# A delta-rule attention stage: L sent to DRAM before its diagonal is set, and two of four solution tiles transposed from a copy

## The chip, the cores and the metric

The kernel runs on one core of one Trainium2 chip. The metric is the device time of one execution in microseconds (us); the comparison is by the median of several runs.

## What is computed

The reference is a small hybrid network on 32 sequences of 256 tokens of 128 features: a gated delta-rule attention layer, a feed-forward layer, a state-space layer over all tokens, and the feed-forward layer again, each on a layer norm and with a residual. The change is in the first of them, whose core is a scan over the tokens:

```python
q, k, v = x @ Wq + bq, x @ Wk + bk, x @ Wv + bv
k = k / max(norm(k), 1e-12)
alpha, beta, gate = sigmoid(x @ Wa + ba), sigmoid(x @ Wb + bb), sigmoid(x @ Wg + bg)
def step(S, ins):
    trans = a_t * (I - b_t * k_t k_t^T)
    S = S @ trans + b_t * v_t k_t^T
    o = (q_t @ S) * g_t
y = o @ Wo + bo
```

The kernel does not scan. For each tile of 128 tokens it forms a triangular matrix L from the products of the keys, the decays and beta, and inverts it; the inverse, applied to the values, gives in one step what the recurrence would have written to the state.

## The kernel before

The tokens make 64 tiles of 128; four tiles (two sequences) are a group, so there are 16 groups. The attention runs as a software pipeline written out by hand, 19 halves long (`in_order`, with `half_args`). Half h begins group h (`b`: keys, norms, decays, L), does the leaf substitution for group h-1 (`s`), the larger blocks of the inversion for group h-2 (`i`), ends group h-3 (`e`: values, queries, output, residual), and prepares the layer norm of group h+1 (`nxt`). Every engine has its own `attention_half` (GpSimd line 550, ScalarE 715, VectorE 987, TensorE 1447) and SP has `leaves_half` (464). Each engine runs its instructions in the order written; between engines stand semaphores, and `done(n)` is the count that belongs to group n.

The inversion starts with the 16x16 blocks on the diagonal of each tile (the leaves), 32 of them in a group. [...] For one group:

- VectorE writes L into the tile `LT` (`gated`, line 982, its second use in a half, called where `LTraw_done` is counted).
- GpSimd sets the diagonal of LT to one, in place, with an affine_select (line 572, the last GpSimd instruction of a half; it waits for `LTraw_done` and counts `LT_done`).
- SP waits for `LT_done` and sends the four tiles to `LT_dram` (line 473, counted by `LT_out`); when they have landed it loads the leaves as 32 rows of 256 into `leafV` (line 484, counted by `leaf_in`).
- In the next half GpSimd does the substitution in place (`leaf_steps`, lines 543 and 547): 14 steps of a product and a subtraction, each waiting for the one before by `leaf_step`. Steps 1 to 3 stand ahead of kinv, the inverse norm of the keys of the group that begins (line 566); steps 4 to 14 behind it.
- VectorE turns the result into `leafR` (line 1062, two times the identity minus V); SP writes it to `R_dram` (line 469), and loads whole tiles back as `Rm` (line 479).
- In the half after that VectorE transposes Rm to Tm (line 1007), and TensorE and VectorE go on with blocks of 32, 64 and 128 (line 1436 multiplies by L, line 1443 by the inverse so far).

In SP's queue the order of a half is: R_dram of group h-1, LT_dram of group h, Rm of group h-1, leafV of group h. In GpSimd's it is: x plus the output bias for the group that ends (line 556, `xb`), var_eps and rstd of the next layer norm (lines 523 and 526), leaf steps 1 to 3, kinv, leaf steps 4 to 14, affine_select.

VectorE's part of a half begins with the statistics of the next layer norm (`mv`, line 942), the key and gate biases, the shift (line 949, which waits for rstd), the transposition to Tm (1007), the value bias (1010), the norm of the keys (1015 and 1017, which kinv waits for), the corrected second values v1 (1022), and kn, the keys times kinv (1032).

Ahead of the ending products TensorE computes, for the first tile of each of the two sequences, the transposed inverse times the values. ScalarE copies it to `w0tok` (half its columns per sequence); TensorE uses it for the correction of the second tiles (line 1485, off-diagonal part of L), which gives v1. Then line 1497 computes for all four tiles `WT`, the values times the inverse with tokens along the free side:

```python
pe.wait_ge(v1_done, done(n))
pe.wait_ge(og_done, done(n - 1))
for t in range(GROUP_TILES):
    last = mm(end_bank[2][:, cols(t)], vtok[k % 2][:, cols(t)], Rm[k % 2][:, cols(t)], start=True, stop=True)
last.then_inc(WT_mm, 1)
```

For the first tiles of the sequences (t = 0 and 2) WT is the transpose of what `w0tok` holds.

Of the kernel before, what the change touches and what calls it, by code (L numbers as in the profile page):

```python
# [14 lines left out]
GROUP_TILES = 4  # L15
# [4 lines left out]
BATCHES = GROUP // SEQ  # L20
# [50 lines left out]
def build(nc, x_in, Wq, bq, Wk, bk, Wv, bv, Wa, ba, Wb, bb, Wg, bg, Wo, bo,  # L71
# [7 lines left out]
    with ctx:  # L79
# [200 lines left out]

        GROUPS = PAIRS * STREAMS
        TILE_LEAF = LEAF * P + LEAF
        LEAF_STEPS = 2 * (LEAF - 2)

        def group_at(n):

# [120 lines left out]
        def _(sp):  # L407
# [56 lines left out]
            def leaves_half(b, s, i, e, nxt):  # L464

                if s is not None:
                    n, k = s
                    sp.wait_ge(leaf_done, done(n))
                    sp.dma_start(dram_leaves(R_dram[k % 2]), leaf_grid(leafR[k % 2][:, :])).then_inc(R_out, 16)
                if b is not None:  # L470
                    n, k = b
                    sp.wait_ge(LT_done, done(n))
                    sp.dma_start(dram_tiles(LT_dram[k % 2]), tile4(LT[k][:, 0:GROUP])).then_inc(LT_out, 16)
                if s is not None:
                    n, k = s
                    sp.wait_ge(WT_mm, done(n - 2))
                    sp.wait_ge(T_done, done(n - 2))
                    sp.wait_ge(R_out, landed(n))
                    sp.dma_start(tile4(Rm[k % 2]), dram_tiles(R_dram[k % 2])).then_inc(R_in, 16)
                if b is not None:  # L480
                    n, k = b
                    sp.wait_ge(LT_out, landed(n))
                    sp.wait_ge(leaf_done, done(n - 2))
                    sp.dma_start(leaf_grid(leafV[k % 2][:, :]), dram_leaves(LT_dram[k % 2])).then_inc(leaf_in, 16)
# [28 lines left out]
        def _(pool):  # L513
# [18 lines left out]
            def leaf_steps(n, k, first, last):  # L532

                V = leaf_grid(leafV[k % 2][:, :])
                for s in range(first, last):
                    below = LEAF - 1 - s
                    prod = leaf_tmp[:, 0:s * below].rearrange("r (c t) -> r c t", t=below)
                    at = LEAF_STEPS * n + 2 * (s - 1)
                    if s == 1:
                        pool.wait_ge(leaf_in, landed(n))  # L540
                    if at > 0:
                        pool.wait_ge(leaf_step, at)
                    nc.gpsimd.tensor_tensor(prod, V[:, s:s + 1, s + 1:LEAF].broadcast_to([leaf_rows, s, below]),  # L543
                                            V[:, 0:s, s:s + 1].broadcast_to([leaf_rows, s, below]),
                                            ALU.mult).then_inc(leaf_step, 1)
                    pool.wait_ge(leaf_step, at + 1)
                    nc.gpsimd.tensor_tensor(V[:, 0:s, s + 1:LEAF], V[:, 0:s, s + 1:LEAF], prod,  # L547
                                            ALU.subtract).then_inc(leaf_step, 1)

            def attention_half(b, s, i, e, nxt):  # L550

                if e is not None:
                    n, k = e
                    pool.wait_ge(xb_done, done(n - 2))
                    pool.wait_ge(x_done, done(n - 2))
                    nc.gpsimd.tensor_tensor(tile4(xb[k % 2]), tile4(x_all[:, at_cols(n)]),
                                            bo_row[:, :].unsqueeze(1).broadcast_to([P, GROUP_TILES, P]),
                                            ALU.add).then_inc(xb_done, 1)
                if nxt is not None:
                    ln_rstd_of(*nxt)  # L560
                if s is not None:
                    leaf_steps(*s, 1, 4)
                if b is not None:
                    n, k = b
                    pool.wait_ge(kmax_done, done(n))
                    nc.gpsimd.tensor_tensor(kinv[k % 2], kss[k % 2], half_neg[:, :], ALU.pow).then_inc(kinv_done, 1)
                if s is not None:
                    leaf_steps(*s, 4, LEAF - 1)
                if b is not None:
                    n, k = b  # L570
                    pool.wait_ge(LTraw_done, done(n))
                    nc.gpsimd.affine_select(out=tile4(LT[k][:, 0:GROUP]), in_=tile4(LT[k][:, 0:GROUP]),
                                            compare_op=ALU.not_equal, fill=1.0, base=0,
                                            pattern=[[0, GROUP_TILES], [-1, P]], channel_multiplier=1).then_inc(LT_done, 1)
# [836 lines left out]
        def _(pe):  # L1411
# [35 lines left out]
            def attention_half(b, s, i, e, nxt):  # L1447
# [43 lines left out]
                    times_M(n, k, 4, Z4_mm)  # L1491
                if e is not None:
                    n, k = e
                    pe.wait_ge(v1_done, done(n))
                    pe.wait_ge(og_done, done(n - 1))
                    for t in range(GROUP_TILES):
                        last = mm(end_bank[2][:, cols(t)], vtok[k % 2][:, cols(t)], Rm[k % 2][:, cols(t)], start=True, stop=True)
                    last.then_inc(WT_mm, 1)
                if i is not None:
# [359 lines left out]
```

## Time and profile before

| | |
|---|---|
| median of 3 runs | 910.78 us (908.26 to 913.4) |
| the profiled execution, its own time | 906.47 us |
| span of the profile (first to last instruction) | 904.7 us |
| busy share of the span | PE 89%, PE weight load 65%, DVE 70%, ACT 59%, POOL 52% |
| mean granted TensorE clock | 0.956 of full speed |
| chain that ended last, by engine | PE 56%, POOL 14%, issue 12%, DVE 7%, DMA 7% |
| DMAs of L to DRAM | 16 of 256 KB, median 2.4 us from issue to landing |
| DMAs of the leaves back | 16 of 32 KB, median 2.6 us |

Busy shares are means over stages with different limits. The attention stage fills about the first 345 us; the feed-forward and state-space stages follow. PE is TensorE, PEld its weight loads, DVE VectorE, ACT ScalarE, POOL GpSimd, and SPq the queue of SP; a line such as L572 is line 572 of the kernel. `arena` is one large tile from which LT, kn, kinv and many others are cut, and `ff` another, which holds Rm, Tm and WT.

### The profile page before, as it was taken

The page shows a single profiled execution, that of the slowest core. Times are in us where ns is not written, and L with a number is a line of the kernel's source. Part 1 is how long each engine was busy: PE and PEld are TensorE (multiplying, and loading weights), DVE is VectorE, ACT ScalarE, POOL GpSimd, SP SyncE. Part 2 cuts the span into 40 slices and gives each one's busy share as a digit, 9 for nine tenths or more (in the row PEclk, how much of TensorE's full clock was granted, in tenths as well). Part 3 has the DMA queues.
Part 4 walks back from the last instruction along what each step waited for, and adds up shares of the span by engine and source line. Part 5 has one row for each costly group of instructions (what it writes and reads, how often), then busy time and mean ns, then how long its engine had stood idle before and what let it go on. Part 6 is the DMA issues. An engine that isn't in the chain of part 4 may idle for free.

```text
span 904.7 us, 16757 instructions
## 1 busy us (share of the span) xinstructions
PE 804.1 (89%) x5274; PEld 588.5 (65%) x5274; DVE 631.1 (70%) x1758; ACT 531.3 (59%) x1037; POOL 469.3 (52%) x803
## 2 busy tenths in 40 slices
PE   1379999999999887999748899999999999969997
PEld 1268888888888664777634465655655555547776
DVE  1357787777787536777665778888878766547775
ACT  2225434433443335777445778888887878647775
POOL 0366666676677401222232489769769866832221
PEclk9979999999999899999856999999999999979999
DMA  7412111111211100000000000000000000001111
GB/s 213 106 28 51 30 27 40 41 28 28 54 27 28 33 9 0 1 0 0 1 1 7 0 2 8 1 1 1 8 1 2 8 1 1 1 1 47 46 46 48
DMA packets 57734, 22.02 MB, mean 24 GB/s; under 512 B 20960, under 2 KB 57312, under 8 KB 57664
## 3 DMA queue, kind: packets, MB, share of 16 engines
q1 hardware_dynamic: 57664, 21.13, 9.1%
q8 instruction: 38, 0.62, 0.3%
q14 instruction: 32, 0.26, 0.1%
HBM read 11.49 MB, written 9.63 MB: 23 GB/s over the span
## 4 chain that ended last, share of the span: by engine, by line
PE 56%; POOL 14%; issue 12%; DVE 7%; DMA 7%; ACT 1%; SPq 0%; POOLq 0%; ACTq 0%; DVEq 0%
PE bank L1619 10%; PE bank L1681 6%; POOL leafV L547 5%; PE bank L1708 4%; POOL leaf_tmp L543 4%; PE bank L1599 4%; PE bank L1598 4%; PE bank L1800 3%; PE bank L1685 3%; PE bank L1722 3%; PE bank L1695 3%; DMA leafV<-LT_dram 2%; PE bank L1694 2%; DMA LT_dram<-arena 2%; PE bank L1716 2%
## 5 line engine op out<-in xcount | busy, mean ns | idle before, releaser
L1306 DVE SCALAR_TENSOR_TENSOR arena<-bank,convw_sb,arena 128x510 f32<-128x510 f32 (+2 forms) x192 | 142.6, 745 | 38.7 <-ACT arena L824 33.9
L523 POOL TENSOR_TENSOR var_eps<-mv,eps_cols 128x4 f32<-128x4 f32 x66 | 14.0, 212 | 276.7 <-DVE mv L928 164.7
L600 POOL TENSOR_TENSOR arena<-arena 128x768 f32<-128x768 f32 x64 | 114.9, 1816 | 12.9 <-ACT arena L851 12.7
L1619 PEld LDWEIGHTS bank<-downT,ff 128*128 128x128 f32 x768 | 89.5, 192 | 8.7 <-DVE ff L1127 6.3
L1619 PE MATMUL bank<-downT,ff 128*128 128x128 f32 x768 | 91.3, 275 | 2.2 <-DVE ff L1127 2.1
L793 ACT ACTIVATE ff<-bank 128x512 f32<-128x512 f32 x96 | 56.8, 592 | 56.7 <-PE bank L1599 56.7
L706 ACT ACTIVATE xn<-x_all,shift,rstd 128x128 f32<-128x128 f32 x136 | 55.6, 480 | 36.1 <-DVE shift L949 36.1
L1681 PE MATMUL bank<-xnT,win_sb 128*128 128x512 f32 x128 | 72.5, 651 | 3.1 <-DVE arena L1306 3.1
L845 ACT ACTIVATE arena<-bank 128x384 f32<-128x384 f32 x128 | 60.1, 491 | 22.0 <-PE bank L1697 21.6
L713 ACT ACTIVATE ff<-bank 128x256 f32<-128x256 f32 (+2 forms) x80 | 34.0, 425 | 66.2 <-PE bank L1443 37.6
L543 POOL TENSOR_TENSOR leaf_tmp<-leafV 32x14 f32<-32x14 f32 (+6 forms) x224 | 56.0, 250 | 32.3 <-DMA leafV<-LT_dram 16.9
L547 POOL TENSOR_TENSOR leafV<-leafV,leaf_tmp 32x14 f32<-32x14 f32 (+6 forms) x224 | 62.4, 279 | 17.5
L526 POOL TENSOR_TENSOR rstd<-var_eps,half_neg 128x4 f32<-128x4 f32 x66 | 67.1, 1017 | 5.6 <-ACT xn L706 0.6
L1127 DVE SCALAR_TENSOR_TENSOR ff<-bank,ff 128x512 f32<-128x512 f32 x96 | 64.4, 687 | 2.0 <-ACT ff L793 0.7
L689 ACT ACTIVATE xnT<-bank 128x512 f32<-128x512 f32 x34 | 20.2, 596 | 76.7 <-PE bank L1430 76.7
L982 DVE SCALAR_TENSOR_TENSOR arena<-bank,arena 128x256 f32<-128x256 f32 (+1 forms) x128 | 44.6, 410 | 24.9 <-PE bank L1515 16.3
L606 POOL TENSOR_TENSOR arena<-arena 128x512 f32<-128x512 f32 x32 | 40.3, 1272 | 38.3 <-DVE arena L1313 37.9
L824 ACT ACTIVATE arena<-bank,convb_sb,convw_sb 128x512 f32<-128x512 f32 x64 | 49.9, 779 | 12.0 <-PE bank L1681 12.0
L696 ACT ACTIVATE xn<-x_all,shift,rstd 128x128 f32 (+1 forms) x128 | 52.4, 482 | 0.0
L1708 PE MATMUL bank<-arena 128*64 128x256 f32 (+1 forms) x512 | 48.4, 332 | 1.7 <-DVE x_all L1178 1.2
L1430 PE MATMUL bank<-tab,xn 128*128 128x128 f32 x136 | 24.7, 312 | 26.8 <-issue 15.6
L1708 PEld LDWEIGHTS bank<-arena 128*64 128x64 f32 x512 | 31.8, 136 | 24.3 <-issue 13.7
(191 smaller groups left out, 2037.8 us busy)
## 6 DMA issues: line engine op xcount, KB each, us to landing
LT_dram<-arena SPq DMA_DIRECT2D x16, 256.0 KB, 2.4
ff<-R_dram SPq DMA_DIRECT2D x16, 256.0 KB, 2.8
out<-x_all SPq DMA_DIRECT2D x8, 512.0 KB, 3.2
x_all<-in_L_attn_a_x SPq DMA_DIRECT2D x7, 512.0 KB, 7.0
tab<-in_tables SPq DMA_DIRECT2D x1, 513.0 KB, 4.9
x_all<-in_L_attn_a_x SPq DMA_DIRECT2D x2, 256.0 KB, 3.0
R_dram<-tab SPq DMA_DIRECT2D x2, 256.0 KB, 2.8
leafV<-LT_dram SPq DMA_DIRECT2D x16, 32.0 KB, 2.6
```

The lines of the kernel that those rows point to most:

```text
L526: nc.gpsimd.tensor_tensor(rstd[u][:, :], var_eps[u][:, :], half_neg[:, :], ALU.pow).then_inc(rstd_done, 1)
L543: nc.gpsimd.tensor_tensor(prod, V[:, s:s + 1, s + 1:LEAF].broadcast_to([leaf_rows, s, below]), V[:, 0:s, s:s + 1].broadcast_to([leaf_rows, ...
L547: nc.gpsimd.tensor_tensor(V[:, 0:s, s + 1:LEAF], V[:, 0:s, s + 1:LEAF], prod, ALU.subtract).then_inc(leaf_step, 1)
L600: nc.gpsimd.tensor_tensor(score[h], cb[g % 2], hgam[h], ALU.mult).then_inc(score_done, 1)
L706: last = nc.scalar.activation(xn[u][:, cols(t)], x_all[:, n % GROUPS * GROUP + t * P:n % GROUPS * GROUP + (t + 1) * P], ACT.Identity, scal ...
L793: nc.scalar.activation(silu_g[u][:, j, :], bank[u][(1, 3, 1)[j]][:, :], ACT.Silu, scale=DEQUANT).then_inc(silu_done[u], 1)
L845: nc.scalar.activation(hgam[h][:, batch * TRI:(batch + 1) * TRI], step_bank[batch][:, 0:TRI], ACT.Exp).then_inc(hgam_done, 1)
L1127: nc.vector.scalar_tensor_tensor(hidT[u][:, j, :], bank[u][(2, 0, 2)[j]][:, :], DEQUANT, silu_g[u][:, j, :], ALU.mult, ALU.mult).then_inc( ...
L1306: nc.vector.scalar_tensor_tensor(acc_of[:, :, s:SEQ], src_of[:, :, 0:SEQ - s], convw_sb[:, r, TAPS - 1 - s:TAPS - s], acc_of[:, :, s:SEQ], ...
L1619: last = mm(to, hidT[u][:, j, cols(t)], downT[:, j, :], start=(j == 0), stop=(j == FF_BLOCKS - 1))
L1681: mm(conv_bank[r % 2][:, :], win_sb[:, INNER + r * P:INNER + (r + 1) * P], xnT[b % XNT_SETS][:, :], start=True, stop=True).then_inc(conv_m ...
L1708: last = mm(y_bank[r][k * HEAD_DIM:(k + 1) * HEAD_DIM, batch * SEQ + c * P:(batch + 1) * SEQ], x_of[:, 2 * batch + c, h * HEAD_DIM:(h + 1) ...
```

## The change

L is sent to DRAM as soon as VectorE has written it, with whatever VectorE left on the diagonal: SP waits for `LTraw_done`. The affine_select stays the last GpSimd instruction of its half, but it now also waits until the DMA has landed (`LT_out`), since it writes the tiles that the DMA reads. The leaves therefore arrive without ones on the diagonal, and the leaf substitution writes them itself with a memset of one column in seventeen of `leafV`; this is one more counted step, and it waits for the affine_select of the group (`LT_done`). On TensorE two of the four tiles of WT come from transpositions of `w0tok`, which stand ahead of the wait for v1; the products for the other two tiles stay behind it.

```diff
--- before.py
+++ after.py
@@ -280,7 +280,7 @@
 
         GROUPS = PAIRS * STREAMS
         TILE_LEAF = LEAF * P + LEAF
-        LEAF_STEPS = 2 * (LEAF - 2)
+        LEAF_STEPS = 2 * (LEAF - 2) + 1
 
         def group_at(n):
 
@@ -469,7 +469,7 @@
                     sp.dma_start(dram_leaves(R_dram[k % 2]), leaf_grid(leafR[k % 2][:, :])).then_inc(R_out, 16)
                 if b is not None:
                     n, k = b
-                    sp.wait_ge(LT_done, done(n))
+                    sp.wait_ge(LTraw_done, done(n))
                     sp.dma_start(dram_tiles(LT_dram[k % 2]), tile4(LT[k][:, 0:GROUP])).then_inc(LT_out, 16)
                 if s is not None:
                     n, k = s
@@ -535,11 +535,14 @@
                 for s in range(first, last):
                     below = LEAF - 1 - s
                     prod = leaf_tmp[:, 0:s * below].rearrange("r (c t) -> r c t", t=below)
-                    at = LEAF_STEPS * n + 2 * (s - 1)
+                    at = LEAF_STEPS * n + 2 * (s - 1) + 1
                     if s == 1:
                         pool.wait_ge(leaf_in, landed(n))
-                    if at > 0:
-                        pool.wait_ge(leaf_step, at)
+                        pool.wait_ge(LT_done, done(n))
+                        if n > 0:
+                            pool.wait_ge(leaf_step, at - 1)
+                        nc.gpsimd.memset(leafV[k % 2][:, 0:LEAF * LEAF:LEAF + 1], 1.0).then_inc(leaf_step, 1)
+                    pool.wait_ge(leaf_step, at)
                     nc.gpsimd.tensor_tensor(prod, V[:, s:s + 1, s + 1:LEAF].broadcast_to([leaf_rows, s, below]),
                                             V[:, 0:s, s:s + 1].broadcast_to([leaf_rows, s, below]),
                                             ALU.mult).then_inc(leaf_step, 1)
@@ -569,6 +572,7 @@
                 if b is not None:
                     n, k = b
                     pool.wait_ge(LTraw_done, done(n))
+                    pool.wait_ge(LT_out, landed(n))
                     nc.gpsimd.affine_select(out=tile4(LT[k][:, 0:GROUP]), in_=tile4(LT[k][:, 0:GROUP]),
                                             compare_op=ALU.not_equal, fill=1.0, base=0,
                                             pattern=[[0, GROUP_TILES], [-1, P]], channel_multiplier=1).then_inc(LT_done, 1)
@@ -1491,9 +1495,11 @@
                     times_M(n, k, 4, Z4_mm)
                 if e is not None:
                     n, k = e
+                    pe.wait_ge(og_done, done(n - 1))
+                    for t in range(BATCHES):
+                        nc.tensor.transpose(end_bank[2][:, cols(2 * t)], w0tok[k % 2][:, cols(t)], ident)
                     pe.wait_ge(v1_done, done(n))
-                    pe.wait_ge(og_done, done(n - 1))
-                    for t in range(GROUP_TILES):
+                    for t in range(1, GROUP_TILES, 2):
                         last = mm(end_bank[2][:, cols(t)], vtok[k % 2][:, cols(t)], Rm[k % 2][:, cols(t)], start=True, stop=True)
                     last.then_inc(WT_mm, 1)
                 if i is not None:
```

## Rows read from the trace of the kernel before

**Rows 1.** Windows: busy time of PE, PEld, DVE, ACT, POOL, then PEclk, DMA.

```profile
180.00:220.00 40.00, 38.34 (x292) 33.58 (x291) 31.62 (x90) 17.31 (x38) 27.36 (x79) 1.00 0.13 31
```

**Rows 2.** Chain of waits, in order of time: start us, us, what.

```profile
70.06 2.31 DMA LT_dram<-arena
...
76.92 0.96 POOL arena L566
...
172.64 0.84 DVE leafR L1062
...
173.87 2.42 DMA LT_dram<-arena
176.31 3.25 DMA leafV<-LT_dram
```

**Rows 3.** GpSimd's timeline: start us, us, engine, line, operation [idle before <-releaser].

```profile
70.00 1.26 POOL L556 TENSOR_TENSOR arena<-x_all,bo_row 128x512 f32<-128x512 f32 x1
...
189.82 0.21 POOL L547 TENSOR_TENSOR leafV<-leafV,leaf_tmp 32x14 f32<-32x14 f32 x1
189.99 0.63 POOL L572 TENSOR_SCALAR_AFFINE_SELECT arena<-arena 128x512 f32<-128x512 f32 x1
190.60 1.42 POOL L556 TENSOR_TENSOR arena<-x_all,bo_row 128x512 f32<-128x512 f32 x1
194.71 0.20 POOL L523 TENSOR_TENSOR var_eps<-mv,eps_cols 128x4 f32<-128x4 f32 x1 [2.69 <-DVE mv L942]
194.99 1.02 POOL L526 TENSOR_TENSOR rstd<-var_eps,half_neg 128x4 f32<-128x4 f32 x1
197.06 0.20 POOL L543 TENSOR_TENSOR leaf_tmp<-leafV 32x14 f32<-32x14 f32 x1 [1.05 <-DMA leafV<-LT_dram]
...
198.77 1.00 POOL L566 TENSOR_TENSOR arena<-arena,half_neg 128x4 f32<-128x4 f32 x1
...
207.25 0.21 POOL L547 TENSOR_TENSOR leafV<-leafV,leaf_tmp 32x14 f32<-32x14 f32 x1
```

**Rows 4.** Timeline of SP's queue: issues of DMAs in the same half.

```profile
191.29 0.49 SPq L473 DMA_DIRECT2D LT_dram<-arena  x1
...
194.16 0.87 SPq L484 DMA_DIRECT2D leafV<-LT_dram  x1
```

**Rows 5.** GpSimd's timeline: first and last affine_select of twelve periods.

```profile
85.53 0.63 POOL L572 TENSOR_SCALAR_AFFINE_SELECT arena<-arena 128x512 f32<-128x512 f32 x1
...
293.50 0.63 POOL L572 TENSOR_SCALAR_AFFINE_SELECT arena<-arena 128x512 f32<-128x512 f32 x1
```

**Rows 6.** GpSimd's timeline in a later half.

```profile
230.11 1.02 POOL L526 TENSOR_TENSOR rstd<-var_eps,half_neg 128x4 f32<-128x4 f32 x1
...
233.45 1.01 POOL L566 TENSOR_TENSOR arena<-arena,half_neg 128x4 f32<-128x4 f32 x1 [0.47 <-DVE arena L1017]
```

**Rows 7.** VectorE's timeline: leafR in three halves.

```profile
51.84 0.41 DVE L1062 SCALAR_TENSOR_TENSOR leafR<-leafV,tab 32x256 f32<-32x256 f32 x1 [0.15 <-POOL leafV L547]
...
190.07 0.83 DVE L1062 SCALAR_TENSOR_TENSOR leafR<-leafV,tab 32x256 f32<-32x256 f32 x1 [1.24 <-POOL leafV L547]
...
312.73 0.40 DVE L1062 SCALAR_TENSOR_TENSOR leafR<-leafV,tab 32x256 f32<-32x256 f32 x1
```

**Rows 8.** Timeline of all engines: transpositions, the product at 1497, kn.

```profile
196.44 0.60 PE L1476 MATMUL bank<-tab,arena 128*128 128x128 f32 x4
...
198.90 1.16 PE L1497 MATMUL bank<-ff,arena 128*128 128x128 f32 x8 [0.57 <-DVE arena L1022]
...
199.80 0.75 DVE L1032 TENSOR_TENSOR arena<-arena 128x512 f32<-128x512 f32 x1 [0.62 <-POOL arena L566]
```

**Rows 9.** Windows, columns as in rows 1, early in the drain.

```profile
304.00:312.00 8.00, 7.35 (x39) 6.99 (x39) 1.97 (x7) 1.16 (x3) 6.28 (x23) 0.66 0.00 0
```

**Rows 10.** TensorE's timeline, just ahead of that window.

```profile
303.18 1.97 PE L1436 MATMUL bank<-ff,arena 128*128 128x64 f32 x8 [2.91 <-DVE ff L1007]
```

## Prediction

> **What bounds it now.** I read the windows first, to see which stages the change can touch: every edited line belongs to the first attention stage (about 25 to 345 us of the span). There TensorE is busy 38.3 of 40 us at full granted clock [rows 1], so it looks like the bound; but matmul ends are modelled, and the chain of waits says something else. Over a typical half (one pass of the software pipeline, one group of four tiles entering) it runs leafR on VectorE, SP, the DMA of L to DRAM, the DMA of the leaves back, GpSimd's leaf steps, leafR again [rows 2]. To see why, the timelines of GpSimd and SP: with S the end of the last leaf step (190.03), leafR runs from S+0.04 to S+0.87, L's DMA is issued at S+1.26, lands at S+3.7 in a usual half (2.42 after its issue), the leaves land about 3.25 later, the steps start near S+7.0, kinv (the power at line 566) at S+8.74, and from there to the next S it is always 8.69 [rows 2, 3, 4]. Twelve such periods, affine_select to affine_select, take 293.50 - 85.53 = 207.97, so 17.33 each [rows 5]. Two kinds of half mix in them: those closed by the leaves (17.4 to 17.6), and four late ones of about 17.1 where VectorE's mv, then rstd, then VectorE's queue set kinv: rstd ends at 231.13, kinv starts 2.32 later, and GpSimd had been idle for 0.47 ahead of it [rows 6].
>
> **The change, part by part.** *L's DMA waits for LTraw_done.* SP is a queue: ahead of this DMA stands the issue of R_dram, which waits for leafR. The affine_select ended at 190.62, leafR at 190.90, and L's DMA was issued at 191.29 [rows 3, 4, 7]. So the wait taken away wasn't the last one, and directly this gives nothing in the steady halves; GpSimd's diagonal was hidden behind leafR and SP.
>
> *The affine_select leaves its place.* That gives something indirectly. leafR takes 0.83 or 0.84 in the thirteen halves where the affine_select has just begun on GpSimd, but 0.40 or 0.41 in the three where none has (two of these stand in [rows 7]). Its long form is a wait for GpSimd, and with GpSimd waiting for the DMA it should take 0.40: S to the issue of L's DMA shrinks from 1.26 to 0.84. The same holds for the bias add of x (line 556): 1.42 behind the affine_select and leafR, 1.26 in a half where leafR was not in its way [rows 3, 7]; I take 1.26.
>
> *The affine_select waits for LT_out.* Behind it in GpSimd's queue stand the next half's bias add, var_eps, rstd and the leaf steps; behind rstd, VectorE's shift, the transposition into T, the norm and kinv. Until now GpSimd did affine_select and bias add while L travelled, and then idled 2.69 for mv [rows 3]. Now, from S: 0.84 to the issue, 2.43 to landing, 0.05 to wake, 0.61 (affine_select to bias add, start to start), 1.26, 0.28 (var_eps to rstd), 1.02 rstd, 2.32 to kinv by VectorE's queue, 8.69 to the next S: 17.50 [rows 2, 3, 6]. mv comes at S+4.68, before the bias add is over at S+5.2, so it is no longer the last. In three of the twelve halves L landed later than 2.43 (two by about 0.44, one by 0.78; one stands in [rows 4]); then the leaves came sooner after it, so the old order lost nothing, but GpSimd would now wait: 0.14 on the average. So 17.50 to 17.64 for 17.33, or +0.17 to +0.31, twelve times: +2.0 to +3.7. The half ahead of them, where leafR was short already, pays more: L lands at 72.37, some 0.14 sooner without the affine_select ahead of it, and 5.54 later (the terms from 0.05 to 2.32) is kinv, at 77.77 in place of 76.92 [rows 2]: +0.9.
>
> The Trainium skill (DMA: Bandwidth & Descriptors, Anatomy of one DMA) puts a DMA at 2.0 us plus its bytes over 436 GB/s, most of the 2 us being the receipt of the last write, and speaks against waiting for it; for L's 256 KB that would be an estimate of 2.6, though fitted on another queue. The sum by it would be 2 us longer; the measured 2.42 decides.
>
> *The memset of the diagonal and its semaphore.* No row shows this form. Below, nothing; above, a leaf step of 32x14, 0.20, plus the 0.08 to the next dependent one [rows 3]. I take 0.28. After it the three steps ahead of kinv take 1.71, so, with the leaves landing near S+6.6, GpSimd reaches kinv at S+8.6, and VectorE lets it start at S+8.8 to 8.95 (the ring less 8.69): hidden by VectorE's queue. Were that cover gone (the leaves landing 0.3 later still), it would cost up to 0.28 a half.
>
> *Two tiles transposed from w0tok.* A transposition of four tiles is 4 instructions and 0.60, the product of four tiles 8 and 1.16 [rows 8]: TensorE has 0.28 less to do, and the two transpositions run in the 0.57 that it waits for v1 [rows 8], so WT comes up to 0.58 sooner. But TensorE next needs kn, which VectorE starts when GpSimd's kinv is done (0.62 idle for it) [rows 8]. So nothing of it reaches the ring in the steady halves. Only in the three draining halves does TensorE set the pace: one at low clock, where it counts double (0.56), one full (0.28), one behind the wait (0.58). That is -1.4; I take -1.2, as the memset is paid once there.
>
> The sum: +2.0 to +3.7, +0.9, -1.2, so +1.7 to +3.4; I take +2.6. The profiled execution took 906.47 (span 904.7), which would become 909.1. The runs shown have a median of 910.78, 4.3 above it, and I put the difference on that: 913.4. A measurement of this kernel tells apart from no change about 0.5%, 4.6 us.
>
> **Rivals.** *Slower: leafR stays long.* If it is 0.83 for its own sake (say, for where the leaves stand when it reads them), S to L's issue stays 1.26 and the bias add may keep its 1.42: the ring is 17.50 + 0.42 + 0.16 = 18.08, twelve times +0.75, plus 0.9 less 1.2: +8.7, so 919.5. It decides as soon as rstd ends later than S+6.9. For it: in nearly all halves leafR is long. Against: the short ones are just those without an affine_select begun ahead of it. The same price comes from any 0.6 a half that I have overlooked in GpSimd's queue.
>
> *Faster: the new wait is covered.* Of GpSimd's idle time 2.69 was to spare. If L lands some 0.4 sooner, or kinv is set again by the leaves, the ring is 0.84 to the issue, 2.43 to landing, 2.84 to 3.25 for the leaves (the short end from 194.16 to the step at 197.06, less 0.07 to wake), 0.07, memset 0.28, 1.71 to kinv, 8.69: 16.86 to 17.27 [rows 2 to 4]. The fast end gains 12 x 0.47 + 1.2 = 6.8, the slow end 12 x 0.06 + 1.2 = 1.9; in the middle 906.4. TensorE, with 0.28 less to do, would allow it. Against: it wants rstd to end by S+6.2 and the terms above say 6.6.
>
> *Slower by the clock.* The one long gap that TensorE has in these rows, 2.91 us ahead of line 1436, is followed by 8 us granted 0.66, that is, partly at 1.2 GHz in place of 2.4, where those eight matmuls alone took 1.97 [rows 9, 10]. My new gaps are under 1 us, two or three a half. If each of twelve halves lost such a stretch it would cost 8 x 0.34 = 2.7 us, up to 33 in all: near 946. The Trainium skill (TensorE: Matmul & The Clock Gate, A second HAM failure mode) says that frequent small gaps between groups of matmuls are enough to throttle it again; the trace, granted 1.00 with a gap like the 0.57 at line 1497 in each half [rows 1, 8], doesn't bear it out so far.
>
> That the change doesn't do what it says is half of my forecast: in the steady halves L doesn't leave sooner because of the new wait, only because leafR is shorter.
>
> **How the numbers follow.** Forecast (ring 17.50 to 17.64): 0.58, of which 0.46 lies within 0.5%, 0.10 above and 0.02 below, as 0.2 a half of error is 2.4 us. Long leafR or the like: 0.22, mostly slower (0.20). Covered wait: 0.15, half of it beyond the bound (0.08). Clock: 0.05. Together faster 0.10, same 0.55, slower 0.35. The range reaches from the middle of the covered case, 906, to just beyond the long leafR, 921; outside are the clock and the far end of the covered case.
>
> **What would show it.** Right: L's DMA still issued about 0.4 after leafR's end; leafR at 0.40; affine_select about 3.3 after S, with GpSimd's idle time ahead of it put down to the DMA, and none for mv; kinv 8.8 to 8.95 after S; halves of 17.5 to 17.64; line 1497 with four instructions after v1 and TensorE's waits at lines 1436 and 1507 grown. Wrong: leafR still 0.83; halves of 17.2 or less; waits at mv or at the leaves still the last ahead of kinv; a granted clock below 1.00 between 100 and 300 us; any difference after the attention stage.

## The result and the profile after

The changed kernel took 918.73 us (median of 12 runs, 914.44 to 924.76); the kernel before, on the same chip, 908.26 (904.98 to 915.42). The ratio is 1.011 with an interval of 1.0078 to 1.0141: slower by 1.1%, some 10 us. Forecast were 913.4, with a loss of 2.6 for the change; the time lies in the range.

The profiled execution of after took 922.27 us (span 920.5, granted clock 0.941), one of its longer runs: their mean span is 917.8. The mean times of the timed runs are 919.1 for after and 909.2 for before, some 10 apart. So where the attention ends in one profile, and what the runs say on the average, are kept apart below. The line numbers are those of the changed file: the affine_select is L576, the bias add L559, the leaf steps L546 and L550, the new memset L544, kinv L569, leafR L1066.

SP's queue in after, one half: start, us, issue.

```profile
104.62 0.32 SPq L469 DMA_DIRECT2D R_dram<-leafR  x1
104.99 0.48 SPq L473 DMA_DIRECT2D LT_dram<-arena  x1
106.41 0.38 SPq L479 DMA_DIRECT2D ff<-R_dram  x1
107.43 0.32 SPq L484 DMA_DIRECT2D leafV<-LT_dram  x1
```

VectorE's timeline in after, the same half.

```profile
104.18 0.41 DVE L1066 SCALAR_TENSOR_TENSOR leafR<-leafV,tab 32x256 f32<-32x256 f32 x1 [1.23 <-POOL leafV L550]
```

GpSimd's timeline in after: the first and the last affine_select of twelve periods, a half between them whose leaves come early, and one whose leaves come late.

```profile
90.05 0.64 POOL L576 TENSOR_SCALAR_AFFINE_SELECT arena<-arena 128x512 f32<-128x512 f32 x1 [3.47 <-DMA LT_dram<-arena]
...
107.61 0.64 POOL L576 TENSOR_SCALAR_AFFINE_SELECT arena<-arena 128x512 f32<-128x512 f32 x1 [3.46 <-DMA LT_dram<-arena]
108.22 1.27 POOL L559 TENSOR_TENSOR arena<-x_all,bo_row 128x512 f32<-128x512 f32 x1
109.44 0.20 POOL L523 TENSOR_TENSOR var_eps<-mv,eps_cols 128x4 f32<-128x4 f32 x1
109.72 1.02 POOL L526 TENSOR_TENSOR rstd<-var_eps,half_neg 128x4 f32<-128x4 f32 x1
110.69 0.12 POOL L544 MEMSET leafV<- 32x16 f32 x1
...
113.02 1.01 POOL L569 TENSOR_TENSOR arena<-arena,half_neg 128x4 f32<-128x4 f32 x1 [0.39 <-DVE arena L1021]
...
213.75 0.64 POOL L576 TENSOR_SCALAR_AFFINE_SELECT arena<-arena 128x512 f32<-128x512 f32 x1 [3.47 <-DMA LT_dram<-arena]
...
217.49 0.12 POOL L544 MEMSET leafV<- 32x16 f32 x1 [0.60 <-DMA leafV<-LT_dram]
...
219.38 1.00 POOL L569 TENSOR_TENSOR arena<-arena,half_neg 128x4 f32<-128x4 f32 x1
...
303.70 0.64 POOL L576 TENSOR_SCALAR_AFFINE_SELECT arena<-arena 128x512 f32<-128x512 f32 x1 [3.48 <-DMA LT_dram<-arena]
```

The first half is the forecast in rows. leafR is short (0.41, where [rows 7] had 0.83), L's issue comes 0.37 after R_dram's (in [rows 4] it came at the same place, behind leafR), GpSimd idles 3.46 for the DMA, the wait for mv of [rows 3] is gone, and kinv waits 0.39 for VectorE's norm. The second half is what was not forecast: the memset waits 0.60 for the leaves, kinv follows without any wait for VectorE, 5.63 after the affine_select in place of 5.41. Twelve periods take 303.70 - 90.05 = 213.65, or 17.80 each (17.33 in [rows 5]).

The last addition to x of the attention, in after and in before (VectorE's timelines).

```profile
351.88 0.69 DVE L1085 TENSOR_TENSOR x_all<-bank,arena 128x512 f32<-128x512 f32 x1 [1.25 <-PE bank L1566]
```

```profile
346.24 0.69 DVE L1081 TENSOR_TENSOR x_all<-bank,arena 128x512 f32<-128x512 f32 x1 [1.25 <-PE bank L1560]
```

So the attention stage costs 5.64 where 2.6 was forecast. The rest of the loss lies behind it, where no line was edited. Windows at equal distances from that addition (the start and two stretches of 40 us; columns as in [rows 1]), after and then before:

```profile
352.57:356.57 4.00, 2.59 (x7) 0.96 (x8) 2.54 (x14) 0.60 (x1) 1.22 (x2) 0.66 0.01 4
512.00:552.00 40.00, 38.68 (x210) 21.79 (x209) 29.41 (x66) 30.20 (x54) 27.30 (x25) 0.87 0.00 1
592.00:632.00 40.00, 39.26 (x218) 22.70 (x218) 30.16 (x69) 29.07 (x53) 27.28 (x23) 0.87 0.01 1
```

```profile
346.93:350.93 4.00, 1.89 (x8) 0.71 (x8) 2.54 (x14) 1.78 (x4) 1.22 (x2) 1.00 0.00 0
506.00:546.00 40.00, 38.68 (x228) 22.34 (x226) 30.89 (x70) 32.31 (x59) 30.84 (x27) 0.96 0.01 1
586.00:626.00 40.00, 39.26 (x247) 23.54 (x245) 33.38 (x75) 32.93 (x61) 31.23 (x26) 1.00 0.00 1
```

The granted clock, 0.66 for 1.00 and 0.87 for 0.96 and 1.00, is lower, and TensorE does 210 and 218 matmuls where it did 228 and 247. In the two long windows its busy time is the same: a busy engine at a lower clock, not one that waits. How much of this is the change cannot be told from one pair of profiles: experiment 6 has a second profile of before.

### The profile page after: what moved, and what is told of

The parts are those of the page before. It is cut to its first block, busy times and chain, and to the rows that moved or that the text cites. A ratio compares the mean times of both kernels' runs of the same rounds, so it can differ in the third digit from the quotient of the medians.

```text
span 920.5 us, 16710 instructions
## 1 busy us (share of the span) xinstructions
PE 817.8 (89%) x5242; PEld 589.9 (64%) x5242; DVE 630.2 (68%) x1758; ACT 533.5 (58%) x1037; POOL 468.3 (51%) x819
## 4 chain that ended last, share of the span: by engine, by line
PE 51%; POOL 17%; issue 13%; DMA 7%; DVE 6%; ACT 1%; SPq 0%; POOLq 0%; ACTq 0%; DVEq 0%
PE bank L1625 9%; PE bank L1687 6%; POOL leafV L550 6%; POOL leaf_tmp L546 5%; PE bank L1714 4%; DMA LT_dram<-arena 4%; PE bank L1605 4%; PE bank L1604 4%; PE bank L1691 3%; PE bank L1806 3%; PE bank L1728 3%; PE bank L1701 3%; DMA leafV<-LT_dram 3%; PE bank L1700 2%; PE bank L1785 2%
## 5 line engine op out<-in xcount | busy, mean ns | idle before, releaser
L550 POOL TENSOR_TENSOR leafV<-leafV,leaf_tmp 32x14 f32<-32x14 f32 (+6 forms) x224 | 62.4, 278 | 17.5
L546 POOL TENSOR_TENSOR leaf_tmp<-leafV 32x14 f32<-32x14 f32 (+6 forms) x224 | 56.0, 250 | 16.4
```

## The experiments

Every ratio below is against the kernel before on the same chip, with its 95% interval; the chip differs between experiments, so times of different experiments are best compared by their ratios. Edits are shown against before (**B**) or after (**A**).

**1. The two parts apart.** First TensorE's part alone, on B:

```diff
-                    pe.wait_ge(v1_done, done(n))
                     pe.wait_ge(og_done, done(n - 1))
-                    for t in range(GROUP_TILES):
+                    for t in range(BATCHES):
+                        nc.tensor.transpose(end_bank[2][:, cols(2 * t)], w0tok[k % 2][:, cols(t)], ident)
+                    pe.wait_ge(v1_done, done(n))
+                    for t in range(1, GROUP_TILES, 2):
```

> The kernel before with the two transpositions alone. Ring theory (GpSimd's queue and the travel of L set the half): steady halves stay at 17.3 us (0.1 less at most), the drain gives back 1.1, the attention stage ends at about 345.5 us instead of 346.9, the time is 1 to 2 us shorter. Rival, TensorE sets the half: each steady half is 0.3 to 0.6 shorter, the stage ends at 338 to 342, the time is 5 to 9 shorter.

Then the diagonal's part alone, on A:

```diff
-                    for t in range(BATCHES):
-                        nc.tensor.transpose(end_bank[2][:, cols(2 * t)], w0tok[k % 2][:, cols(t)], ident)
                     pe.wait_ge(v1_done, done(n))
-                    for t in range(1, GROUP_TILES, 2):
+                    for t in range(GROUP_TILES):
```

> The change without the transpositions. Ring theory: halves of 17.8 us as with the whole change, the drain 1.1 longer than with it, the attention stage ends 6 to 8 us later than in the kernel before, the time is 1 us longer than with the whole change (about 10 to 12 over the kernel before, if the 5 us that the whole change loses behind the attention stage come with the later end of it; 6 to 8, if those belong to the transpositions).

The transpositions alone took 918.98, 1.0079 (1.0042 to 1.0115), where 1.2 us less had been forecast for them; the diagonal's part alone 916.94, 1.0052 (1.0014 to 1.009). So either part costs by itself what both were to cost together, and more. The attention ends (last addition to x) at 351.33 in the first and 355.45 in the second, in place of the 345.5 expected of the first and of 6 to 8 us over before for the second.

**2. The affine_select moved behind the bias add.** On A, it goes into the next half, between the bias add and var_eps, so that GpSimd should work while L travels.

```diff
-                if b is not None:
-                    n, k = b
-                    pool.wait_ge(LTraw_done, done(n))
-                    pool.wait_ge(LT_out, landed(n))
-                    nc.gpsimd.affine_select(
...
+                if s is not None:
+                    n, k = s
+                    pool.wait_ge(LTraw_done, done(n))
+                    pool.wait_ge(LT_out, landed(n))
+                    nc.gpsimd.affine_select(
...
                 if nxt is not None:
                     ln_rstd_of(*nxt)
```

> The change with the affine_select moved from the end of a half to the next half, between the bias add of x and var_eps, so that GpSimd does the bias add while L travels. Theory (the wait for the landing of L holds up the bias add, rstd and kinv): rstd ends when mv allows it again, about 6.05 after the last leaf step, or the leaves set the pace; halves of 17.1 to 17.4, the attention stage ends at 344 to 347 us, the time is 0 to 3 us under the kernel before. Rival (the memset, its semaphore or slower leaf loads cost the time): halves stay at 17.7 or more and the time 6 or more over the kernel before.

It took 927.25, 1.0163 (1.012 to 1.0206), from six runs, the slowest of all; 0 to 3 us under before was expected. GpSimd's and VectorE's timelines of that kernel:

```profile
231.01 1.25 POOL L559 TENSOR_TENSOR arena<-x_all,bo_row 128x512 f32<-128x512 f32 x1
231.08 1.47 DVE L1066 SCALAR_TENSOR_TENSOR leafR<-leafV,tab 32x256 f32<-32x256 f32 x1 [1.26 <-POOL leafV L550]
```

The bias add now starts as soon as the last leaf step is over, ahead of leafR, and leafR takes 1.47: it ends 0.29 behind the bias add, about as it ended behind the affine_select in [rows 7]. L's DMA goes out at 232.94 for it, 1.89 after the last leaf step, where after has 0.85. So the leaves come later and set kinv: the halves are 17.66 where they land early and 17.8 to 18.6 from 121 us on, not 17.1 to 17.4. That settles one step of the prediction: leafR's long form is a wait for GpSimd. The Trainium skill (SBUF — State Buffer, Who interferes with whom) says that a VectorE instruction with two SBUF inputs contends with a GpSimd instruction that reads SBUF; 0.41, 0.83 and 1.47 for the same instruction agree.

**3. L ahead of R_dram in SP's queue.** On A:

```diff
+                if b is not None:
+                    n, k = b
+                    sp.wait_ge(LTraw_done, done(n))
+                    sp.dma_start(dram_tiles(LT_dram[k % 2]), tile4(LT[k][:, 0:GROUP])).then_inc(LT_out, 16)
                 if s is not None:
                     n, k = s
                     sp.wait_ge(leaf_done, done(n))
                     sp.dma_start(dram_leaves(R_dram[k % 2]), leaf_grid(leafR[k % 2][:, :])).then_inc(R_out, 16)
-                if b is not None:
-                    n, k = b
-                    sp.wait_ge(LTraw_done, done(n))
-                    sp.dma_start(dram_tiles(LT_dram[k % 2]), tile4(LT[k][:, 0:GROUP])).then_inc(LT_out, 16)
```

> The change with SP's order altered: L's DMA ahead of that of R. Theory (SP's queue behind leafR held L back, so that the new wait for LTraw_done gave nothing): L is issued about 1.2 before the last leaf step in place of 0.85 after it, GpSimd's wait for its landing shrinks from 3.5 to about 1.4, rstd is set by mv, halves of 16.8 to 17.1, the attention stage ends at 340 to 343 us, the time is 3 to 7 under the kernel before. Rival (L is late for another reason, or TensorE binds): L still lands more than 3 after the last step, halves of 17.4 or more, the time as with the change.

It took 911.24, 0.9977 (0.9943 to 1.0011): as long as before, where 3 to 7 us less was expected, and 7.5 us less than after by the medians, 9.2 by the mean spans (908.6), though these were taken on another chip; the ratios differ by 1.3%. Its regular halves are 16.8 as expected; three others lose 0.7 to 2.0 each, with leaves that take 3.9 to 4.3. So the ring gets back what it lost when L, for which GpSimd now waits, no longer stands behind leafR.

**4. The order of TensorE's products, and whether they are there.** On B, the products of the first tiles ahead of the wait for v1, no transpositions:

```diff
-                    pe.wait_ge(v1_done, done(n))
                     pe.wait_ge(og_done, done(n - 1))
-                    for t in range(GROUP_TILES):
+                    for t in (0, 2, 1, 3):
+                        if t == 1:
+                            pe.wait_ge(v1_done, done(n))
```

> The kernel before, with the products for the first tiles moved ahead of the wait for v1, still as products: TensorE's order as in the change, its work as before. Theory A (the transpositions themselves, or the work they take from TensorE, let its granted clock fall more often, and that is the 7 us that they cost alone): time within 3 us of the kernel before, mean granted clock as there (0.945). Theory B (the new order ahead of the wait costs, whatever stands there): time 5 to 8 over the kernel before, granted clock 0.940 to 0.942.

And on B, the transpositions where the change puts them, with all four products kept behind the wait:

```diff
-                    pe.wait_ge(v1_done, done(n))
                     pe.wait_ge(og_done, done(n - 1))
+                    for t in range(BATCHES):
+                        nc.tensor.transpose(end_bank[2][:, cols(2 * t)], w0tok[k % 2][:, cols(t)], ident)
+                    pe.wait_ge(v1_done, done(n))
                     for t in range(GROUP_TILES):
```

> The kernel before with the two transpositions ahead of the wait for v1 and all four products kept behind it (they write the same places again): transpositions added, no work taken away. If less work on TensorE is what lets the clock fall, time and mean clock are those of the kernel before (within 3 us, 0.945). If the transpositions as such do it, time is 5 to 8 over it, mean clock near 0.941. TensorE has 0.3 us a half more to do; by the ring theory none of that shows.

They took 912.22, 1.0003 (0.9968 to 1.0038), and 909.25, 0.9997 (0.9969 to 1.0025). Neither the order nor the transpositions cost anything beyond the interval of 0.3 to 0.4%. What is left of the edit is that TensorE issues less.

**5. L first, with the products.** The kernel of 3, first with TensorE's edit undone as in 1 (second diff), then with the loop of 4 (first diff) in its place:

> L's DMA ahead of R's in SP's queue, with the change's diagonal and without its transpositions (four products behind v1). Ring theory: halves of 16.8 to 17.1 where no DMA is late, the attention stage ends at 343 to 346. If the transpositions cost 5 us or more by the clock whatever the ring is, the time is 3 to 6 under that of the version with them, so 4 to 7 under the kernel before, with a mean clock of 0.945 or more. If that cost belongs to the old ring alone, it is within 2 of the version with them.

> As the one with L first and four products, but two of the products ahead of the wait for v1. Theory A: as that one or up to 3 us faster, since TensorE's queue is nearer to being the bound there and two products fill a wait. Theory B (the order costs): 3 or more slower than that one.

905.22, 0.9975 (0.9934 to 1.0016), and 906.42, 0.9961 (0.993 to 0.9993). In the second, SP's queue and GpSimd's timeline show regular halves as short as those of experiment 3:

```profile
135.66 0.37 SPq L469 DMA_DIRECT2D LT_dram<-arena  x1
137.30 0.32 SPq L473 DMA_DIRECT2D R_dram<-leafR  x1
```

```profile
121.32 0.64 POOL L576 TENSOR_SCALAR_AFFINE_SELECT arena<-arena 128x512 f32<-128x512 f32 x1 [1.32 <-DMA LT_dram<-arena]
...
138.16 0.64 POOL L576 TENSOR_SCALAR_AFFINE_SELECT arena<-arena 128x512 f32<-128x512 f32 x1 [1.34 <-DMA LT_dram<-arena]
```

16.84 a half, with 1.32 of waiting for L in place of 3.46. By its ratio this version is faster than before by 0.4% (0.1 to 0.7); as before against itself comes out at 0.9972 in experiment 6, a gain over before is not shown. Against after it is clear.

**6. Again, and with nothing changed.** The first kernel of 1 once more, A with the transpositions and all four products (the second diff of 4, on A), and B itself:

> The kernel before with the change of TensorE's part alone, once more, for a second look at where its time goes. Clock theory (less TensorE work, and so stretches granted less than 1.00): the median is again 5 to 10 us over the kernel before (914 to 919), the mean granted clock of its runs near 0.941 where before has 0.946, and the look shows stretches below 1.00 in the attention stage or right behind it. Rival (the first look was a bad draw of DMAs that landed late): the median is within 3 us of the kernel before, and the clock like its.

> The change, with the two transpositions where it puts them but all four products kept behind the wait (they write the same values again). Clock theory (it is the removed products): like the change without its TensorE part, 0.5% over the kernel before (912 to 917) with a mean granted clock near 0.946. Ring theory (the diagonal's wait alone makes the loss): the same as the changed kernel, 1.011 (917 to 920).

> The kernel before, unchanged, as one more of the kernels that are timed: it shows what the interval is when nothing differs. Every theory: 1.000 within 0.4%. If loads of the leaves and of Rm that land 3.9 us or more after their issue come from the change, this look has none; if they come in any kernel, it has one to three.

They took 918.22, 1.0065 (1.0029 to 1.0101); 917.43, 1.0089 (1.0049 to 1.0128); 908.69, 0.9972 (0.9939 to 1.0004). The loss of the transpositions is no draw.

The second profile of before bears on what was read above. Its attention ends at 344.30, 1.9 sooner than in the first, so by it the change costs 7.6 there and not 5.6. Its windows at the same distances from that end (columns as in [rows 1]):

```profile
344.99:348.99 4.00, 2.50 (x8) 0.76 (x8) 2.54 (x14) 1.65 (x4) 1.22 (x2) 0.80 0.00 0
504.06:544.06 40.00, 39.13 (x201) 21.36 (x200) 26.21 (x62) 28.93 (x51) 25.59 (x23) 0.83 0.00 1
584.06:624.06 40.00, 39.26 (x238) 23.36 (x237) 31.14 (x74) 31.42 (x58) 30.18 (x26) 0.96 0.00 1
```

So dips behind the attention come in before too, and from the addition to the end of the span it took 565.9 here, 558.4 in its first profile and 568.6 in after. It has no leaves or Rm that took 3.9 us or more; the first profile of before has one Rm of 3.93.

Until then I held less work on TensorE, and so a lower clock, to be its whole cause. But the attention in the second profile of the transpositions ends late too (below), and the dip of the clock in its steady halves stands behind a load of Rm that lands late. VectorE's timeline and two windows of that profile:

```profile
198.12 0.71 DVE L1007 STREAM_TRANSPOSE ff<-ff 128x512 f32<-128x512 f32 x1 [1.69 <-DMA ff<-R_dram]
```

```profile
196.00:200.00 4.00, 2.77 (x25) 2.55 (x24) 2.31 (x5) 2.46 (x6) 1.45 (x7) 1.00 0.09 11
200.00:204.00 4.00, 3.64 (x19) 3.36 (x18) 3.38 (x8) 1.15 (x3) 3.28 (x9) 0.64 0.00 0
```

The Rm issued at 193.63 lands 4.5 later, in place of 2.8; VectorE and then TensorE wait, and only after that stands 0.64. So what makes loads land late? In the DMA view two queues carry instructions. Three stretches of 2.4 us, each from the issue of the leaves, in after (two) and in this kernel:

```profile
q1 hardware_dynamic: 1056, 0.30, 52.0%
issues: line engine op xcount, KB each, median us to landing
leafV<-LT_dram SPq DMA_DIRECT2D x1, 32.0 KB, 2.3
...
q1 hardware_dynamic: 1028, 0.29, 56.9%
q8 instruction: 1, 0.02, 3.2%
issues: line engine op xcount, KB each, median us to landing
leafV<-LT_dram SPq DMA_DIRECT2D x1, 32.0 KB, 3.9
```

```profile
q1 hardware_dynamic: 1030, 0.29, 55.3%
q8 instruction: 1, 0.02, 2.7%
issues: line engine op xcount, KB each, median us to landing
leafV<-LT_dram SPq DMA_DIRECT2D x1, 32.0 KB, 3.4
```

The first stretch begins at 107.43, the second at 213.57, the third at 283.82. The load without a packet of queue q8 lands in 2.3, those with it in 3.4 and 3.9. The 14 profiles (before, after and the twelve of the experiments) say the same. Leaves, from the third half on: 101 loads with no such packet starting within 2.4 us behind the issue, mean 2.53, none over 3.12; 95 with one, mean 3.33, up to 4.31. Rm, from the second half on: 145 without, mean 2.85, one of them over 3.1 (4.6, with a packet 2.5 behind its issue); 65 with one, mean 3.11, 16 of them 3.4 to 4.6. It is no rule without exception: 20 of the 95 loads of leaves with a packet landed within 2.85, 15 of them in the three kernels with L first, and in 19 the packet started 1.7 us or more behind the issue.

Over a whole profile q8 carries 38 packets and 0.62 MB, 16 KB each. The Trainium skill (Runtime: NRT & Kernel Launch, Instruction fetch mechanics) says that each engine refills its instructions in blocks of 16 KB, 256 instructions, through a queue of its own, mostly hidden. The size agrees; hidden they are not here. In the attention q8 has about one packet in a half. In before these fall within 1.3 us of the leaves' issue from 106 to 195 us, and from 208 us on 3 to 6 us ahead of it; in after they fall 0.8 to 1.9 behind it in every half from 125 to 304 us. Replacing two products by two transpositions takes two matmuls, two weight loads and one wait from each half of TensorE's stream: the traces count 265 of its instructions in a steady half of before and 260 in after. With the 256 instructions a block just named, an estimate is that the fetch comes 9 instructions sooner from half to half in before and 4 in after, so that in after it would stay beside the same load for longer. The last experiment tests this.

**7. The count of instructions restored, without work.** The first kernel of 1, with ten waits on a count long reached, which make five instructions:

```diff
                     for t in range(BATCHES):
                         nc.tensor.transpose(end_bank[2][:, cols(2 * t)], w0tok[k % 2][:, cols(t)], ident)
+                    for _ in range(10):
+                        pe.wait_ge(og_done, done(n - 1))
                     pe.wait_ge(v1_done, done(n))
```

> The kernel before with the change of TensorE's part alone (two products replaced by two transpositions), but with ten more waits on a semaphore that has long been reached, which add five instructions to TensorE's stream in a half and no work: the stream of a half then has as many instructions as in the kernel before, where the transpositions alone left it five shorter (two matmuls, two weight loads, one wait). Theory by instruction fetch (the shorter stream keeps a fetch of TensorE's instructions on top of the loads of the leaves and of Rm in every half): the fetches drift ahead of those loads again from about 200 us on, the leaves land in 2.2 to 2.6 there, no Rm takes 4 us, the attention ends within 2 us of the kernel before (344 to 348 for the last addition to x), and the median is within 0.4% of it. Theory by TensorE's work (less of it lowers the clock): nothing changes against the transpositions alone, 914 to 919, a ratio near 1.007, a mean granted clock near 0.941, and the attention ends at 349 to 352.

It took 912.32, 1.0012 (0.9972 to 1.0052). A load of the leaves late in the attention (DMA view from 280.45 on), and a window behind the attention and one 240 us later:

```profile
q1 hardware_dynamic: 1056, 0.30, 54.5%
issues: line engine op xcount, KB each, median us to landing
leafV<-LT_dram SPq DMA_DIRECT2D x1, 32.0 KB, 2.3
```

```profile
346.35:350.35 4.00, 2.75 (x7) 1.05 (x8) 2.54 (x13) 0.60 (x1) 1.22 (x2) 0.65 0.00 0
...
586.00:626.00 40.00, 39.26 (x218) 22.68 (x219) 29.79 (x69) 29.08 (x52) 27.14 (x24) 0.87 0.00 1
```

The last additions to x of four profiles: the transpositions again, the restored count, A with all products, and B again.

```profile
349.44 0.69 DVE L1081 TENSOR_TENSOR x_all<-bank,arena 128x512 f32<-128x512 f32 x1 [1.25 <-PE bank L1562]
```

```profile
345.66 0.69 DVE L1081 TENSOR_TENSOR x_all<-bank,arena 128x512 f32<-128x512 f32 x1 [1.25 <-PE bank L1564]
```

```profile
354.51 0.69 DVE L1085 TENSOR_TENSOR x_all<-bank,arena 128x512 f32<-128x512 f32 x1 [1.25 <-PE bank L1566]
```

```profile
344.30 0.69 DVE L1081 TENSOR_TENSOR x_all<-bank,arena 128x512 f32<-128x512 f32 x1 [1.25 <-PE bank L1560]
```

The packets of q8 stand 3 to 6.5 ahead of the leaves' issue from 209 us on, all leaves from there on land in 2.3 to 2.5, no Rm takes over 3.5, and the attention ends at 345.66, between the two profiles of before (346.24 and 344.30). The trace counts 265 instructions of TensorE in a half again. Five instructions that do nothing give back 4 to 6 us, and the time is that of before within the interval. So most of what the transpositions cost by themselves comes from where the fetch falls. The ten waits may also hold TensorE up a little, and they were not added to before or to after: that it is the fetch and not this delay rests on the packets and landings, which moved as expected, and that they would mend after too is not shown.

The clock behind the attention stays as in after (0.65 and 0.87). The first of these dips says little, as windows right behind the attention have 0.57 to 0.81 in five of the eight profiles with all products too. The mean granted clock over each set of runs says more. It is 0.939 to 0.941 in the six sets in which two products are gone (after, both of the transpositions, experiments 2, 3 and 7), and 0.945 to 0.951 in the eight in which all are there. The sorting ties the clock to the missing products; how a stage 250 us later comes to it is open. Experiment 7 carries the lower clock, and its ratio of 1.0012 (0.9972 to 1.0052) leaves for it at most some 5 us, and perhaps nothing.

## Why the prediction came out as it did

**L does not leave sooner because of the new wait; leafR gets short:** held. 0.41 in every steady half, L issued at S+0.85 (0.84 forecast), and experiment 2 shows what leafR waits for.

**The ring of 17.50 to 17.64:** the chain of terms held. The affine_select starts 3.46 to 3.48 after S in the halves in which L is not late, where 3.32 was summed (GpSimd begins 0.18 behind L's landing as SP saw it, not 0.05), and kinv 8.88 after S (104.14, 0.04 ahead of leafR), in the forecast 8.8 to 8.95. Undisturbed periods are 17.56 to 17.57, 2.8 over twelve; two landings of L 0.45 late add 0.9. That makes 3.7, the upper end of the 2.0 to 3.7 given. The half ahead of them paid 1.0 for 0.9 (kinv at 77.88, where 76.92 stands in [rows 2]).

**The memset, hidden by VectorE's queue: here it failed.** The memset is cheaper than taken (0.20 with the step to the next), but the sum let the leaves land near S+6.6, as in before. In seven of twelve halves they took 3.7 to 4.2 from their issue, kinv was set by them, and the period grew by 0.1 to 0.7. That is +2.0 over twelve. The prediction named the case (leaves 0.3 later still, up to 0.28 a half) and gave it no cause and no weight. All seven have a packet of q8 1.3 to 1.9 behind their issue; that the fetch is what delays them in after is read from this, and from experiment 7 on the other kernel. 3.7 + 2.0 + 1.0, less 1.1 for the drain, makes the 5.6 that was measured.

**Two tiles transposed, -1.2:** the drain gave 1.1, so the term was sized well for what it counted. It counted TensorE's time and not its stream of instructions. By itself this part costs 0.7 to 0.8%, in place of a gain, of which experiment 7 gives back most.

**The clock rival** was meant for gaps within the halves. In after the granted clock there is that of [rows 1]:

```profile
180.00:220.00 40.00, 37.82 (x284) 32.37 (x283) 30.18 (x90) 17.74 (x39) 26.31 (x79) 1.00 0.13 31
```

The gaps are there (0.39 ahead of kinv on GpSimd, 0.36 for v1 on TensorE) and 1.00 stands beside them. So the rule of frequent small gaps, which the prediction quotes from the Trainium skill, isn't borne out in after's steady halves. What is lost behind the attention stood in no term of the sum: the mean times on the one chip differ by 10, the attention by 5.6 or, with the second profile of before, 7.6, which leaves 2.4 to 4.4 for it, as an estimate from few profiles and many runs.

**Long leafR, covered wait:** neither. The forecast's own case was the right one in the ring, and its loss of 2.6, for 10 measured, was too low by the disturbed loads, by a transposition part that cost instead of gaining, and by a loss behind the attention that it hadn't in its sum. The likeliest outcome given (no change beyond 0.5%, 0.55) did not come. Of the chance for slower (0.35), 0.20 rested on a leafR that stays long, which isn't what happened; the upper end of the range was set by the same rival, so that 918.73 lies inside it is luck. A difference behind the attention stood only among the signs that would show the prediction wrong.

That the products, kept, make the attention of the changed kernel end at 354.51, 2.6 later than in after, can be read from that trace in parts. The start costs 0.7 more (the third leafR comes 0.7 later), the twelve halves 0.5 and the drain, with its products back, 1.5. Its undisturbed halves are 17.6 as in after. Five early loads of leaves take 3.35 to 4.14, each with a packet of q8; later ones are free of it, but L lands late three times (3.42, 2.97 and 2.93, the first with a packet 0.9 behind its issue). What stays open is why L lands late without a packet, and what behind the attention answers to work that is missing in it.

## What to carry to other kernels

Where a ring of waits runs through a DMA, that DMA should stand first in its queue: LT_dram ahead of R_dram was worth some 7.5 us here, the diagonal's wait alone nothing but loss. Other work for the engine that waits is no gain by itself: in experiment 2 it fell on leafR, which the DMA waited for, and that was the slowest kernel. Count an edit's instructions as well as its time: in a loop whose pass is about one block of instruction fetch long (260 and 265 instructions of TensorE a half here, and about one packet), a handful more or less moves the fetch onto a latency-bound load or off it. When a part that should be free costs 7 us, restore its instruction count without its work before explaining it by the work. And profile the kernel before twice: its own two profiles differ by 1.9 us in the attention and 7.5 behind it.

## What the runs showed of the hardware that was not expected

- Loads of 32 KB (the leaves) with a 16 KB packet of instructions within 2.4 us behind their issue landed in 3.33 on the average, those without in 2.53; of the loads of 256 KB (Rm) with one, 16 of 65 took 3.4 to 4.6, where those without have a mean of 2.85.
- Five instructions without work, 16 times, moved the end of the attention by 4 to 6 us (345.66 for 349.44 and 351.33 in two profiles).
- The stages behind the attention took 558.4 and 565.9 in two profiles of the same kernel, with granted clocks of 0.96 and 0.83 in the same 40 us.
- GpSimd starts 0.18 us after SP has seen the same DMA land.
- A two-input VectorE instruction of 0.41 us took 1.47 behind a GpSimd instruction of 1.25 that began 0.07 ahead of it.
